# The order of VectorE's value splits, maxima and accumulation in a tile's first step of an attention kernel

**Trace summary.** How to read it: one execution, slowest core, us unless ns; L and a number is a source line. 1 busy time by engine, 2 the same in 40 slices (tenths; PEclk the granted TensorE clock), 3 DMA queues, 4 the chain that set the end, 5 groups by cost and what they waited for, 6 DMA issues and landing times.

```text
span 1718.8 us, 30082 instructions
## 1 busy us (share of the span) xinstructions
PE 1665.9 (97%) x9579; PEld 845.3 (49%) x9579; DVE 1328.5 (77%) x3370; ACT 1129.4 (66%) x2464; POOL 583.6 (34%) x1046
## 2 busy tenths in 40 slices
PE   4789999999999999999999999999999999999999
PEld 3445455544544445545454445555454444554444
DVE  6687888778788787777878788877877878777765
ACT  6676766657667666666767566666766766666663
POOL 2223333333334233333333333333333323343320
PEclk9799999999999999999999999999999999999999
DMA  9347888978978888986878978886897988997886
GB/s 280 72 80 144 151 147 147 151 133 151 163 134 152 146 153 153 165 153 114 161 134 162 175 137 151 149 151 127 154 159 143 162 139 146 160 159 141 143 154 128
DMA packets 910775, 254.57 MB, mean 148 GB/s; under 512 B 897368, under 2 KB 899930, under 8 KB 910298
## 3 DMA queue, kind: packets, MB, share of 16 engines
q1 hardware_dynamic: 899920, 228.99, 76.7%
q10 hardware_dynamic: 9162, 17.37, 3.5%
q0 software_dynamic: 1536, 6.29, 1.1%
HBM read 19.79 MB, written 8.39 MB: 16 GB/s over the span
## 4 chain that ended last, share of the span: by engine, by line
PE 81%; DVE 5%; issue 5%; DMA 3%; ACT 3%; POOL 2%; SPq 1%; ACTq 0%; DVEq 0%; POOLq 0%
PE bank L647 6%; PE bank L648 6%; PE bank L649 6%; PE bank L650 6%; PE bank L752 5%; PE bank L754 5%; PE bank L753 5%; PE bank L691 4%; PE bank L693 4%; PE bank L692 4%; PE bank L659 4%; DMA XT<-XS 2%; DVE F L1464 2%; PE bank L420 2%; PE bank L421 2%
## 5 line engine op out<-in xcount | busy, mean ns | idle before, releaser
L1040 ACT ACTIVATE P<-P,nm 128x512 f32<-128x512 f32 (+7 forms) x512 | 394.4, 771 | 449.7 <-DVE nm L1450 449.5
L1450 DVE CUSTOM_DVE_ANT_0 P<-bank,mask,neg 128x512 f32<-128x512 f32 (+7 forms) x512 | 399.1, 815 | 270.6 <-PE bank L659 259.2
L1681 POOL TENSOR_SCALAR sn<-sm 128x1 f32<-128x1 f32 x512 | 203.8, 399 | 934.1 <-ACT P L1040 923.6
L1035 ACT ACTIVATE F<-P,rc 128x512 f16<-128x512 f32 (+7 forms) x512 | 378.6, 767 | 81.2 <-DVE rc L1458 60.0
L1464 DVE SCALAR_TENSOR_TENSOR F<-P,rc,F 128x512 f16<-128x512 f32 (+7 forms) x512 | 416.0, 825 | 2.7 <-ACT F L1035 2.3
L647 PE MATMUL bank<-K,Q 128*128 128x512 f16 (+3 forms) x760 | 248.7, 327 | 0.0
L648 PE MATMUL bank<-K,Q 128*128 128x512 f16 (+3 forms) x760 | 248.7, 327 | 0.0
L649 PE MATMUL bank<-K,Q 128*128 128x512 f16 (+3 forms) x760 | 248.7, 327 | 0.0
L650 PE MATMUL bank<-K,Q 128*128 128x512 f16 (+3 forms) x760 | 248.6, 327 | 0.0
L752 PE MATMUL bank<-WO,YH 128*128 128x512 f16 x512 | 194.3, 379 | 3.4 <-DVE YL L1470 2.0
L754 PE MATMUL bank<-WO,YL 128*128 128x512 f16 x512 | 194.1, 379 | 0.0
(11 more groups left out here) (230 smaller groups left out, 2878.7 us busy)
## 6 DMA issues: line engine op xcount, KB each, us to landing
out<-X ACTq DMA_DIRECT2D x31, 256.0 KB, 3.8
X<-in_x ACTq DMA_DIRECT2D x28, 256.0 KB, 3.1
FT<-F SPq DMA_TRANSPOSE x348, 4.3
wo<-in_Wo POOLq DMA_DIRECT2D x4, 1024.0 KB, 7.7
V<-CC SPq DMA_DIRECT2D x32, 64.0 KB, 2.8
Q<-QS SPq DMA_TRANSPOSE x128, 4.0
X<-in_x SPq DMA_DIRECT2D x4, 256.0 KB, 7.3
kv<-in_Wkv_up POOLq DMA_DIRECT2D x1, 1024.0 KB, 11.6
```

The lines of the kernel that those rows point to most:

```text
L1035: return e.eng.activation(dst, src, ACT.Copy, scale=scale)
L1040: e.eng.activation(m.P[:, u % 4, 0:w], m.P[:, u % 4, 0:w], ACT.Exp, bias=m.nm[:, u % 8:u % 8 + 1], scale=-1.0, accum_out=m.sm[:, u % 8:u % ...
L1450: e.eng.tensor_tensor_reduce(out=m.P[:, u % 4, 0:w], in0=m.pS[u % 2][:, off:off + w], in1=m.mask[:, 1024 - w:1024], scale=m.neg[:, :], sca ...
```

**Timings so far.**

| | before |
|---|---|
| median of three runs | 1722.79 us |
| profiled execution | 1720.58 us |
| its span | 1718.8 us |
| granted TensorE clock, mean | 0.991 |
| TensorE busy | 1665.9 us (97%) |
| VectorE busy | 1328.5 us (77%) |
| ScalarE busy | 1129.4 us (66%) |
| GpSimd busy | 583.6 us (34%) |

**Reference program.**

```python
xn = _layernorm(x)
# attention on xn
c_Q = rms_norm(x @ Wq_down, q_norm_w)
q_nop = c_Q @ Wq_up;  q_pe = rope(c_Q @ Wq_pe)
c_KV = rms_norm(x @ Wkv_down, kv_norm_w)
k_nop, v = split(c_KV @ Wkv_up);  k_pe = rope(rms_norm(x @ Wk_pe, k_pe_norm_w))
scores = einsum('bhqd,bhkd->bhqk', q, k) * SCALE
attn = softmax(where(mask, scores, min))
y = einsum('bhqk,bhkd->bhqd', attn, v)
attention = y.reshape(B, T, 16 * 128) @ Wo
# feed-forward on xn
ffn = einsum('bsd,od->bso', ternary(xn), ternary(weight) + rram_variation)
return x + attention + ffn
```

**Change tried.** In VectorE's program, the split of step n - 1 now comes before the two maxima at g = 0 as well, as it did at g = 1 (and wherever the scores of step n + 2 are wide). In a narrow tile's first step the accumulation of the tile before now comes ahead of the step's own split. No instruction is added, taken away or altered.

```diff
     for n in range(N):
         t, g = divmod(n, NG)
         broad = n + AHEAD < N and wide(where(n + AHEAD)[1])
-        first = broad or g == 1
+        first = broad or g <= 1
         for p in range(2):
@@
             if p and n + 2 * AHEAD < N:
                 queries.queries_lo(n + 2 * AHEAD)
             if p and soon(n):
-                values_lo(n)
                 if t and g == 0:
                     accumulate(t - 1)
+                values_lo(n)
```

**After the run.** The edit hardly moved the run time (-0.35%).

| | before | after |
|---|---|---|
| median, 8 runs each | 1722.69 us (1718.19 to 1725.10) | 1715.19 us (1714.10 to 1716.64) |
| ratio, 95% interval | | 0.9965 (0.9952 to 0.9977) |
| span of the profiled execution | 1718.8 us | 1712.3 us |
| TensorE busy | 1665.9 us | 1662.3 us |
| first output product (first L752) starts at | 111.48 us | 108.15 us |

The kernel became faster by 0.35%, with an interval from 0.23% to 0.48%. The spans differ by 6.5 us, but 3.3 us of that is there before the first output product starts, ahead of any instruction that the change moves. Only 3.2 us arise behind it.

The account below looks back on a forecast made before the run. TensorE, busy for 97% of the span, was taken to set the pace. The first edit's 2.9 us at best became about 2 us, the second edit 0: 1722.8 less 2 gives 1720.8 us, range 1716.5 to 1724.5 us.

Parts of the forecast that it names:

- expected to end 0.55 us sooner: In the traced narrow first step, the split could start at 372.60 and end 0.55 us sooner, covering TensorE's 0.51 us idle.
- ready long before: In the traced step, the last step's values were claimed ready well ahead, so their split could start at 372.60.
- later maxima would cost nothing: Maxima 0.6 us later in the nine steps fall on VectorE's and ScalarE's slack; next score pair starts at about 377.
- 2.9 us in six such waits; that is the most this edit can return: TensorE's feed-forward product waits for the split lost 2.9 us in six places, the first edit's largest possible gain.
- three of the nine steps have nothing to give: In three of the nine steps the maxima leave no gap or the feed-forward product isn't reached as early.
- part turns into waits that end later: Of the 2.9 us at best, part becomes waits that end later, leaving about 2 us.
- expected sum of 2 us: Whole change: 2.9 us less at best, about 2 us after part turns into other waits, a change of 0.1%.
- taken at nothing: Swapping accumulation and split in fifteen steps: TensorE's 1.1 us in three waits stay under the split's name; gain taken 0.
- The strongest slower way: Fifteen steps: ready split stands behind waiting accumulation; 0.7 us more each loses 10 us, returns 1.5, about 1731 us; slower chance 0.07.
- the largest chance: Whole kernel: time within 0.3% of before, chance 0.84; faster by over 0.3% 0.09, slower by over 0.3% 0.07.

**Why the prediction was right in kind and short in size.**

The main cause: in nine first steps, where a narrow tile follows a wide one, the feed-forward product of TensorE waited for VectorE's split of the last step's values, and the split stood behind two row maxima, of which the first needs scores that TensorE has only just made. With the split ahead of the maxima alone, and the accumulation left where it was, the kernel took 1715.2 us against 1720.2 us (ratio 0.9966, 0.9954 to 0.9979), as with both edits, and each of the nine starts came 0.11 us after the matmul before it instead of 0.78, 0.27 and 0.72 us: 4.3 us in all. With the split put one instruction later than in the kernel before, these distances were 1.05, 0.67 and 1.25 us, and the kernel took 0.27% more.

Point by point:

- That TensorE sets the pace and that the split holds it up in the nine steps was right. The split was expected to end 0.55 us sooner. In the traced step it started 0.68 us before L489, the matmul ahead of the product, instead of 0.04 us behind L489's start, so 0.72 us sooner: it no longer waits for the scores either. The values were not "ready long before", as was said, but 0.39 us before the first maximum: ScalarE ended their high part at 372.21. In one of the three-block steps the kernel before even shows VectorE idle for 1.37 us for the scores, ahead of the first maximum, with ready values standing behind it. The rows are from ScalarE's timeline before, and from VectorE's before and after:

```profile
579.58 0.59 ACT L1035 ACTIVATE YH<-bank 128x512 f16<-128x512 f32 x1
```

```profile
581.62 0.62 DVE L1450 CUSTOM_DVE_ANT_0 P<-bank,mask,neg 128x384 f32<-128x384 f32 x1 [1.37 <-PE bank L659]
...
582.70 0.69 DVE L1470 SCALAR_TENSOR_TENSOR YL<-bank,YH 128x512 f16<-128x512 f32 x1
```

```profile
576.39 0.69 DVE L1470 SCALAR_TENSOR_TENSOR YL<-bank,YH 128x512 f16<-128x512 f32 x1
577.81 0.62 DVE L1450 CUSTOM_DVE_ANT_0 P<-bank,mask,neg 128x384 f32<-128x384 f32 x1 [0.73 <-PE bank L659]
```

  There the split fills time in which VectorE had nothing to do, and the maximum starts when the scores come, as before.
- That later maxima would cost nothing was right: up to the next tile's down product, some 30 us later, each of the nine stretches was shorter by the whole gain (0.69, 0.17 and 0.62 us with the split moved alone).
- The step that failed is "2.9 us in six such waits; that is the most this edit can return". That step took the profile's list of TensorE's waits for the split as a cap on the gain, and the list is no upper bound. It counts a wait from the modelled end of the preceding matmul, 0.27 us after its start, while an unhindered matmul starts 0.11 us after it. 9 x 0.16 us = 1.4 us were missing, and 2.9 + 1.4 = 4.3 us is what the starts show. With it fell the claim that three of the nine steps have nothing to give: the steps of two key blocks have no listed wait, and gave 0.16 us each.
- That "part turns into waits that end later" did not come true for this edit either: the same 0.67, 0.16 and 0.61 to 0.62 us were gained in each of three traces with the edit, and none was given back at the next output product. The expected sum of 2 us should have been 4.3 us.
- The second edit, the accumulation ahead of the split in fifteen steps, was taken at nothing, and in the time that holds: with it alone the ratio to the kernel before was 1.0005 (0.9994 to 1.0017). The output product waits for the later of two instructions that stand back to back, so 1.1 us in three waits were renamed. The traces show a small loss beside it: at the three one-block tiles the pair ends later and a product of the queries waits 0.07 to 0.08 us more, 0.2 us in all.
- The strongest slower way had the split, once ready, stand behind an accumulation that waits for the tile's products, at 0.7 us in each of the fifteen steps. It exists in kind, as this loss, but in three steps and at a tenth of the size.
- The time: 1720.8 us was forecast with a range from 1716.5 us. The measured median, 1715.19 us, is 1.3 us under that end; the ratio 0.9965 applied to the 1722.79 us of the forecast gives 1716.8 us, just inside. Of the 7.5 us between the two medians, 4.3 us are the gaps. The remaining 3.2 us are no effect that the runs confirm. On another occasion both edits gave 4.2 us (1716.05 against 1720.23 us, ratio 0.9976), the median of before was 1720.2 us there and 1722.7 us in the first comparison, and in the profiles the opening part took from 108.2 to 112.4 us with the same instructions. The interval of the first comparison (0.9952 to 0.9977) holds 0.9975, which is 4.3 us, near its edge. The granted clock of TensorE may hold part of the rest. On the other occasion the kernel before had a median of 1719.5 us in the 20 runs with a mean granted clock of at least 0.991 and of 1723.6 us in the five with 0.989 or less. In the first comparison five of its eight runs took 1722.6 us or more, against at most 1716.64 us after the change, where every run had at least 0.991; the clocks of those five runs are not on record, so this is not shown. The best estimate of the gain is about 0.25%, from the starts in the traces. That is within the 0.3% that the forecast gave the largest chance, while the first median ratio lies past it. That 1716.8 us is still inside the range is owed to the range's width, not to the sum of 2 us.

**What to carry to other kernels.**

When a list of waits is used as a cap on a gain, measure the gap from start to start instead, and take off the distance that the same two matmuls have where nothing holds them; on an engine whose records overlap, as TensorE's do here by 0.16 us, shorter delays are lost time that no list shows. In an in-order queue, an instruction whose inputs are ready belongs ahead of one that still waits for the bottleneck engine, above all if the bottleneck engine waits for it. Swapping two back-to-back instructions that one consumer needs both changes the name of its wait and hardly its end; what can change is when the pair starts, and so all that stands behind it.

**What the runs showed that was not expected.**

The opening 110 us vary by 4.2 us from execution to execution with the same instructions: the first output product started at 108.15, 109.75, 109.81, 110.38, 111.48 and 112.37 us. Two things differ in them. Loads and transposes land at other times: the first product of the queries that reads the transposed C (L484) started at 45.97 us in the earliest of these and at 48.33 us in the latest. And the granted clock between 50 and 80 us was another; the windows of the kernel before, the kernel after, the kernel before once more and the kernel after once more, in this order (us, busy us of PE, PEld, DVE, ACT and POOL, granted clock, DMA share, GB/s), read:

```profile
50.00:80.00 30.00, 22.52 (x109) 14.88 (x109) 21.49 (x58) 22.00 (x41) 7.83 (x15) 0.73 0.19 38
```

```profile
50.00:80.00 30.00, 20.65 (x112) 12.36 (x111) 23.29 (x63) 21.26 (x40) 7.73 (x16) 0.83 0.19 38
```

```profile
50.00:80.00 30.00, 21.18 (x118) 13.04 (x117) 22.42 (x62) 22.12 (x41) 8.47 (x16) 0.81 0.19 38
```

```profile
50.00:80.00 30.00, 23.03 (x109) 15.08 (x108) 22.48 (x63) 22.02 (x41) 7.66 (x15) 0.73 0.19 38
```

The two with a clock of 0.73 started the first output product at 111.48 and 112.37 us, the two with 0.81 and 0.83 at 110.38 and 108.15 us. The two traces with one edit each had 0.82. From L484 to the first output product the four traces with 0.81 to 0.83 took 62.1 to 62.8 us, and the two with 0.73 took 64.0 and 64.5 us. So of the 4.2 us between the earliest and the latest opening, 2.36 us were there when L484 started and 1.86 us arose behind it, in step with the lower clock. The waits for one and the same transposing DMA ranged from 0.33 to 1.43 us between executions. A difference of 3 us between single traces of this kernel, 0.2%, needs no cause in the code.
